# Keys by token turned from their bf16 copy, keys before queries, two banks for values

## The edit

Keys are made before queries. For each key tile, ScalarE makes a bf16 copy `k_near` with the bias in it, besides the tile itself; queries keep their bf16 copy. The keys by token come from four matmuls of `k_near` against a bf16 unit matrix, so VectorE only copies them to bf16. The values by token use two banks in turn. The unit matrix is built once at the start, by GpSimd and VectorE, and one broadcast of a bias is gone.

```diff
-            for n, m in enumerate("qkv"):
+            for n, m in enumerate("kqv"):
...
-                    m, o = "qk"[n // KT], slice(n % KT * P, (n % KT + 1) * P)
+                    m, o = "kq"[n // KT], slice(n % KT * P, (n % KT + 1) * P)
...
-                def by_token(m, j, parts, bank):
-                    steps = [(a, w, k) for k in range(KT) for a, w in ((x_hi, w_hi[m]), (x_lo, w_hi[m]), (x_hi, w_lo[m]))[:parts]]
+                pe.wait_ge(w_split, 6)
+                pe.wait_ge(k_near_made.sem, upto(k_near_made, (c + 1) * KT - 1, KT, turn))
+                for j in range(UNIT):
+                    tokens = slice(j * P, (j + 1) * P)
+                    pe.wait_ge(key_moved.sem, upto(key_moved, c * UNIT + j - 1, UNIT, turn))
+                    for h in range(KT):
+                        last = nc.tensor.matmul(ps_key[:, h * P:(h + 1) * P], k_near[:, s, h, tokens], unit_near[:], start=True, stop=True)
+                    last.then_inc(key_done.sem, 1)
+                    pe.wait_ge(value_moved.sem, upto(value_moved, c * UNIT + j - 2, UNIT, turn))
+                    steps = [(a, w, k) for k in range(KT) for a, w in ((x_hi, w_hi["v"]), (x_lo, w_hi["v"]), (x_hi, w_lo["v"]))]
                     for q, (a, w, k) in enumerate(steps):
-                        last = nc.tensor.matmul(bank[:], a[:, s, k, j * P:(j + 1) * P], w[:, k], start=q == 0, stop=q == len(steps) - 1)
-                    return last
-
-                pe.wait_ge(w_split, 6)
-                for j in range(UNIT):
-                    pe.wait_ge(key_moved.sem, upto(key_moved, c * UNIT + j - 1, UNIT, turn))
-                    by_token("k", j, 1, ps_key).then_inc(key_done.sem, 1)
-                    pe.wait_ge(value_moved.sem, upto(value_moved, c * UNIT + j - 1, UNIT, turn))
-                    by_token("v", j, 3, ps_value).then_inc(value_done.sem, 1)
+                        last = nc.tensor.matmul(ps_value[(c * UNIT + j) % 2][:], a[:, s, k, tokens], w[:, k], start=q == 0, stop=q == len(steps) - 1)
+                    last.then_inc(value_done.sem, 1)
...
-                    bias, scale = (bias_qs, QSCALE) if n < KT else (bias_k, 1.0)
+                    bias, scale = (bias_k, 1.0) if n < KT else (bias_qs, QSCALE)
                     if n < KT:
+                        act.wait_ge(key_done.sem, upto(key_done, (c - 1) * UNIT - 1, UNIT, turn))
+                        nc.scalar.activation(k_near[:, c % 2, n], ps_proj[n % 2][:, 0:CH], ACT.Identity,
+                                             bias=bias[:, n:n + 1]).then_inc(k_near_made.sem, 1)
+                    else:
                         b, at = place(c, turn)
                         wait_apart(act)
-                        nc.scalar.activation(q_near[:, b * KT + n, bass.ds(at, CH)], ps_proj[n % 2][:, 0:CH], ACT.Identity,
-                                             bias=bias[:, n:n + 1], scale=scale).then_inc(near_made, 1)
+                        nc.scalar.activation(q_near[:, b * KT + n - KT, bass.ds(at, CH)], ps_proj[n % 2][:, 0:CH], ACT.Identity,
+                                             bias=bias[:, n - KT:n - KT + 1], scale=scale).then_inc(near_made, 1)
...
-                    nc.vector.tensor_tensor(k_tok[:, slot], ps_key[:], bias_k_row[:], ALU.add).then_inc(key_moved.sem, 1)
+                    nc.vector.tensor_copy(k_tok[:, slot], ps_key[:]).then_inc(key_moved.sem, 1)
...
-                    nc.vector.tensor_tensor(v_out[:, slot], ps_value[:], bias_v_row[:], ALU.add).then_inc(value_moved.sem, 1)
+                    nc.vector.tensor_tensor(v_out[:, slot], ps_value[slot][:], bias_v_row[:], ALU.add).then_inc(value_moved.sem, 1)
```

More of the change, by code:

```diff
@@ L131, in project @@
         bias_q, bias_qs, bias_k = sb("bias_q", [P, KT]), sb("bias_qs", [P, KT]), sb("bias_k", [P, KT])
-        bias_k_row, bias_v_row = sb("bias_k_row", [P, C]), sb("bias_v_row", [P, C])
+        bias_v_row = sb("bias_v_row", [P, C])
         proj = sb("proj", [P, 2, CH])
@@ L138, in project @@
         ones_col = sb("ones_col", [P, 1], BF16)
+        k_near = sb("k_near", [P, 2, KT, CH], BF16)
+        square, unit_near = sb("square", [P, P]), sb("unit_near", [P, P], BF16)
         ps_proj = [ps(f"ps_proj{i}") for i in range(2)]
-        ps_key, ps_value = ps("ps_key"), ps("ps_value")
+        ps_key, ps_value = ps("ps_key"), [ps(f"ps_value{i}") for i in range(2)]
         ps_gram, ps_ksum = ps("ps_gram"), ps("ps_ksum")
-        w_loaded, b_loaded = [sem(f"w{m}_loaded") for m in "qkv"], sem("b_loaded")
-        w_split, ones_set = sem("w_split"), sem("ones_set")
+        w_loaded, b_loaded = [sem(f"w{m}_loaded") for m in "kqv"], sem("b_loaded")
+        w_split, ones_set, square_set = sem("w_split"), sem("ones_set"), sem("square_set")
         x_loaded = [stream(f"x_loaded{i}", 0, 16) for i in range(2)]
@@ L150, in project @@
         parts_stored = [stream(f"parts_stored{i}", 1, 32) for i in range(4)]
-        key_done, key_moved = stream("key_done"), stream("key_moved", 1)
+        key_done, key_moved = stream("key_done", 2 * UNIT), stream("key_moved", 1)
+        k_near_made = stream("k_near_made")
         value_done = stream("value_done", 2 * UNIT)
-        value_moved = stream("value_moved", 1)
+        value_moved = stream("value_moved", 2)
         value_stored = [stream(f"value_stored{i}", 1, 16) for i in range(2)]
@@ L172, in window @@
                     sp.wait_ge(parts_made.sem, upto(parts_made, c * 2 * KT + n, 2 * KT, turn))
-                    hi, lo = (t["q_hi"], t["q_lo"]) if n < KT else (t["k_hi"], t["k_lo"])
+                    hi, lo = (t["k_hi"], t["k_lo"]) if n < KT else (t["q_hi"], t["q_lo"])
                     row = b * C + n % KT * P
@@ L200, in _ @@
             load_x(0, None)
+            nc.gpsimd.memset(square[:], 0.0).then_inc(square_set, 1)
+            pool.wait_ge(square_set, 1)
+            nc.gpsimd.affine_select(out=square[:], in_=square[:], compare_op=ALU.not_equal, fill=1.0, base=0,
+                                    pattern=[[-1, P]], channel_multiplier=1).then_inc(square_set, 1)
             with nc.allow_non_contiguous_dma(reason="512 biases"):
@@ L203, in _ @@
                 pool.dma_start(bias_k[:], t["bk"].rearrange("(k p) -> p k", p=P)).then_inc(b_loaded, 16)
-            pool.dma_start(bias_k_row[:], t["bk"].partition_broadcast(P)).then_inc(b_loaded, 16)
             pool.dma_start(bias_v_row[:], t["bv"].partition_broadcast(P)).then_inc(b_loaded, 16)
@@ L209, in _ @@
         def _(pe):
+            pe.sem_inc(key_done.sem, key_done.open)
             pe.sem_inc(value_done.sem, value_done.open)
             pe.sem_inc(gram_done.sem, gram_done.open)
-            pe.wait_ge(ones_set, 1)
+            pe.wait_ge(ones_set, 2)
             def window(c, turn):
@@ L251, in _ @@
             act.sem_inc(proj_moved.sem, proj_moved.open)
-            act.wait_ge(b_loaded, 64)
+            act.wait_ge(b_loaded, 48)
             nc.scalar.activation(bias_qs[:], bias_q[:], ACT.Copy, scale=QSCALE).then_inc(own_act, 1)
@@ L277, in _ @@
             nc.vector.memset(ones_col[:], 1.0).then_inc(ones_set, 1)
+            dve.wait_ge(square_set, 2)
+            nc.vector.tensor_copy(unit_near[:], square[:]).then_inc(ones_set, 1)
             nc.vector.memset(gram[:], 0.0).then_inc(own.sem, own.one())
@@ L295, in _ @@
                 nc.vector.tensor_tensor(w_lo[m][:], w_raw[:, n], w_hi[m][:].bitcast(F32), ALU.subtract).then_inc(w_split, 1)
-            dve.wait_ge(b_loaded, 64)
+            dve.wait_ge(b_loaded, 48)
             def window(c, turn):
```

## The program it belongs to

```python
q = heads(_conv1x1(x, Wq, bq))      # x: 2 x 512 x 48 x 48, so 2 x 2304 tokens of 512 channels
k = heads(_conv1x1(x, Wk, bk))      # W: 512 x 512, 8 heads of 64
v = heads(_conv1x1(x, Wv, bv))
scores = jnp.einsum('bhnd,bhmd->bhnm', q, k) * DHEAD ** (-0.5)
kth = jax.lax.top_k(scores, TOPK)[0][..., -1:]                      # TOPK = 128
masked = jnp.where(scores >= kth, scores, jnp.finfo(scores.dtype).min)
o = jnp.einsum('bhnm,bhmd->bhnd', jax.nn.softmax(masked, axis=-1), v)
...   # output projection, residual, two more 1x1 convolutions with batch norm
```

## The kernel as it stood

| what | before |
|---|---|
| median of 3 runs (lowest to highest) | 4678.31 us (4674.05 to 4680.01) |
| the profiled execution's own time | 4679.59 us |
| its span | 4677.9 us |
| busy in the span: TensorE, weight loads, VectorE, ScalarE, GpSimd | 88%, 67%, 78%, 68%, 27% |
| mean granted clock of TensorE | 0.958 |
| TensorE busy, 250 to 300 us (inside `project`) | 47.48 of 50 us, clock 1.00 |
| VectorE busy, same stretch | 26.81 us |
| ScalarE busy, same stretch | 9.50 us |

### Profiler output for the unedited kernel

One profiled execution on the slowest core, in us unless ns is written; L12 is line 12 of the kernel. 1 busy time (PEld: TensorE's weight loads), 2 busy tenths in 40 slices (PEclk: granted clock), 3 DMA queues, 4 the chain that ended last, 5 costly groups with the idle time before them and its releaser, 6 DMA issues. The chain is left out here.

```text
span 4677.9 us, 78727 instructions
## 1 busy us (share of the span) xinstructions
PE 4113.5 (88%) x22836; PEld 3144.6 (67%) x22836; DVE 3626.9 (78%) x6897; ACT 3196.6 (68%) x3382; POOL 1274.1 (27%) x3450
## 2 busy tenths in 40 slices
PE   8997699999979999999777999997999679998996
PEld 7884566666656666666555666665665568887996
DVE  5555799999989999999898999998997443335455
ACT  1221799999979999999677999997997234440002
POOL 0000344434433444343333343442442210000000
PEclk9997699999989999999889999998999889998998
DMA  5442112102112020211101012110110752325334
GB/s 175 158 146 65 43 29 48 46 27 48 33 36 48 25 49 25 49 45 29 41 22 43 26 45 49 28 47 22 45 29 12 200 145 110 112 108 178 94 94 175
DMA packets 253461, 321.54 MB, mean 69 GB/s; under 512 B 105936, under 2 KB 237360, under 8 KB 247792
## 3 DMA queue, kind: packets, MB, share of 16 engines
q1 hardware_dynamic: 241168, 286.83, 21.7%
q0 software_dynamic: 4832, 19.40, 1.3%
q10 hardware_dynamic: 6912, 9.44, 0.6%
HBM read 202.04 MB, written 113.54 MB: 67 GB/s over the span
## 5 line engine op out<-in xcount | busy, mean ns | idle before, releaser
L843 ACT ACTIVATE marks<-scores,now 128x2304 fp8e5<-128x2304 f32 x864 | 1909.6, 2210 | 157.0 <-DVE scores L912 136.1
L774 PE MATMUL ps_o<-probs,vals 128*65 128x384 f32 x3456 | 1263.1, 488 | 8.0 <-ACT probs L850 7.9
L740 PE MATMUL ps_s<-keys,q_rows 128*128 128x384 f32 x3456 | 797.3, 367 | 215.5 <-ACT q_cols L861 105.9
L912 DVE TENSOR_SCALAR_CACHE_REDUCE scores<-ps_s 128x1152 f32<-128x1152 f32 x576 | 776.8, 1349 | 93.8 <-PE ps_s L740 93.5
L740 PEld LDWEIGHTS ps_s<-keys,q_rows 128*128 128x128 f32 x3456 | 605.9, 195 | 333.0 <-ACT q_cols L861 147.8
L753 PE MATMUL ps_t<-q_cols,keys 128*128 128x384 f32 x1728 | 787.1, 456 | 14.7 <-issue 14.7
L940 DVE MAX8 segment_top<-low 128x8 f32<-128x576 f32 x1152 | 787.5, 745 | 3.0 <-issue 2.6
L933 DVE SCALAR_TENSOR_TENSOR low<-marks,scores 128x2304 f32<-128x2304 fp8e5 x288 | 735.7, 2554 | 22.7 <-issue 20.5
L850 ACT ACTIVATE probs<-ps_t 128x768 f32<-128x768 f32 x864 | 690.3, 799 | 30.1 <-PE ps_t L764 27.7
L774 PEld LDWEIGHTS ps_o<-probs,vals 128*65 128x65 f32 x3456 | 435.3, 137 | 350.2 <-issue 322.5
L756 PE MATMUL ps_t<-q_cols,keys_one 66*128 66x384 f32 x1728 | 589.1, 341 | 0.0
(11 more groups left out here) (243 smaller groups left out, 6665.2 us busy)
## 6 DMA issues: line engine op xcount, KB each, us to landing
scratch_h<-h SPq DMA_DIRECT2D x16, 2304.0 KB, 7.6
h_raw<-scratch_h SPq DMA_DIRECT2D x192, 192.0 KB, 2.4
q_rows<-scratch_q_hi SPq DMA_DIRECT2D x192, 96.0 KB, 2.4
q_rows<-scratch_q_lo SPq DMA_DIRECT2D x192, 96.0 KB, 2.5
q_cols<-scratch_q_hi SPq DMA_DIRECT2D x192, 96.0 KB, 2.4
x_raw<-in_x POOLq DMA_DIRECT2D x12, 768.0 KB, 5.5
scratch_q_hi<-part_hi SPq DMA_DIRECT2D x48, 192.0 KB, 1.9
scratch_q_lo<-part_lo SPq DMA_DIRECT2D x48, 192.0 KB, 1.9
```

What stands on the lines that cost most here:

```text
L740: last = nc.tensor.matmul(ps_s[:, c, 0:UQ], q_rows[:, u % 2, part, j * P:(j + 1) * P], keys[:, u // UNITS_PER_HEAD % 2, (h * 3 + c) * UQ:( ...
L774: last = nc.tensor.matmul(ps_o[0:D + 1, 0:UQ], vals[:, head, 2 * p + c], probs[:, (u * CHUNK_PAIRS + p) % 2, c], start=p == 0 and c == 0, ...
L843: nc.scalar.activation(marks[:, u % RING * UNIT + j], kept_scores(u, j), ACT.Sign, bias=now[:, u % RING, j, 0:1], scale=-1.0, accum_out=co ...
L912: nc.vector.tensor_scalar(kept_scores(u, j)[:, h * (N // 2):(h + 1) * (N // 2)].rearrange("p (c x) -> p c x", c=3), ps_s[:, :, 0:UQ], 1.0, ...
```

## Expected

TensorE was taken to bound the projection; 0.6 us gained in each of 11 chunks and about 1.7 in the last sum to 8 us, hence 4670 us, range 4662 to 4679.

## On the chip

The edit cost 0.62% of the run time.

The kernel after takes 4709.01 us (median of 6, 4705.48 to 4714.45) against 4679.16 us (6 runs, 4674.05 to 4683.35): 29.85 us more. The ratio is 1.0062 with a 95% interval of 1.0051 to 1.0073. The forecast was 4670 us, so the change went the other way.

The account below looks back on a forecast made before the run.

Parts of the forecast that it names:

- The sum went over the projection alone: Projection: eleven chunks gain 0.6 us each, the last about 1.7; the sum is 8 us, giving 4670 us.
- should change little: VectorE's move of the keys by token: a plain copy out of the bank replaces an addition, with little change.
- Turning costs 0.4 us a group in place of 1.00: Projection on TensorE: four turning matmuls replace four key matmuls, 0.6 us saved per group, 36 groups, 21 us nominal.
- What is saved ahead of the wait for the keys makes the wait longer: First group of each chunk: TensorE already waits 1.26 us for k_tok; time saved ahead of that lengthens the wait.
- the later last move adds 0.6 us: Last tile, queries last: bf16 copy first, own move 0.58 us later, so VectorE's chain and first Gram step start 0.6 us later.
- the gap grows from 1.26 to 2.5 us a chunk: TensorE's idle ahead of the Gram matmuls should grow from 1.26 to about 2.5 us a chunk.
- A chunk gains 0.6 us: Projection: a chunk gains 2 x 0.6 us and loses 0.6, so 0.6 us, 11 times.
- TensorE works at full clock: Projection: TensorE taken as the bound, busy 47.5 of 50 us at full clock in its stretch.
- The way to the other side: Projection: turning between float32 matmuls costs as much as the projection did; some 7 us slower, 4685 us; slower given 0.07.

## Looking back

### Why the prediction was wrong

The main cause of the 29.85 us is not in the projection. The attention stage searches the 128th score of each row from a first guess, and repairs a unit of three tiles of rows in a branch when this has not settled. The change gave the search other first guesses: six units were repaired in place of five, and the stage took 24.8 us longer. One repair holds VectorE, and TensorE behind it, for some 25 us (24.67 us in the last one). With the repairs left out of both kernels, the one after took 4547.83 us and the one before 4550.51 us, so nothing of the loss remained. The guesses moved because the keys by token, from which they are made, were projected from the rounded hi parts before, and are bf16 copies of three-part keys after. With the old projection put back in the new order, the five old repairs came back and the kernel took 4686.70 us; with the kernel before projecting these keys from three parts, the six new ones came, at the same units. That kernel took 4756.2 us, and 49.4 us of the increase came ahead of the attention stage, from the added matmuls.

Point by point:

- *The sum went over the projection alone, and put all stages behind it at no change.* This step failed: of the 30.3 us between the profiled spans, 24.8 us lie in the attention stage, about the wait that one more repair makes. The sum took for granted that all stages behind do the same work, while their work hangs on values that the change rounds in another way. The forecast said of the plain copy that it "should change little"; that holds for its time (0.68 us, as the addition), and the values were not looked at.
- *Turning costs 0.4 us a group in place of 1.00.* Right in kind: 0.28 us.
- *What is saved ahead of the wait for the keys makes the wait longer, and the later last move adds 0.6 us: the gap grows from 1.26 to 2.5 us a chunk.* Right: 2.49 us in most chunks.
- *A chunk gains 0.6 us.* In the one chunk where the clock stayed at full, the period fell from 30.31 to 29.54 us, 0.77 us.
- *TensorE works at full clock.* This step failed as well: it was read from the kernel before, where the idle stretches were 1.26 us, and kept for gaps of twice that. At 10 of the 11 gaps the granted clock went from 1.00 to 0.50, and 18.8 us of full clock were not granted. The Trainium skill says in "TensorE: Matmul & The Clock Gate", section "What's actually happening", that half rate is the default state and that activity releases it. The trace agrees, with 0.50 behind the gaps and 1.00 again further into the dense work. So the attention stage started 5.0 us later in place of 8 us earlier. From the first chunk's gap to the last, ten chunks with nine of the falls took 310.4 us, where ten of 29.54 us would take 295.4; by this estimate the stage would have started some 10 us earlier than before, had the clock stayed at full.
- *The way to the other side was to be a dear turn of the keys, 4685 us.* The turn was cheap, 0.28 us. The time came out above even that, by another way.

By the profiles, 5.0 us up to the attention stage, 24.8 us in it and 0.5 us behind it make up the 30.3 us between the spans. The 5.0 us are less firm as a part of the total: the stages behind the attention stage took between 1043 and 1049 us from trace to trace. That the gap was what took the projection's gain is shown by one more run: with VectorE's split of the next x moved out of the way of the first keys, no gap was left, the clock stayed at 1.00 through the projection, and the kernel took 4667.82 us, less than before in spite of six repairs.

Open: whether such keys bring more repairs on other inputs. One unit left the list and two joined it, and a first guess moved by one part in 16,000 left the list as it was.

### What to carry to other kernels

Before the time of a change is summed, ask whether it alters values, be it in the last bits, and whether anything downstream branches on them: count the runs of the branch's lines in the profile, before and after. Where work is taken off TensorE ahead of a wait, the wait grows and can cost clock on top; move the work that holds up the wait first.

### What the runs showed of the hardware

How often the clock fell went with the length of the gap in this stretch: never in 11 gaps of 1.26 us, in two places with 11 gaps of 1.9 us, at 10 of 11 gaps of some 2.5 us (at 9 of 11 in the trace of the kernel after with the repairs left out), and not at all through the projection where the gap was taken away. A chunk with a fall took 30.87 to 31.17 us (the first one 32.41) where the one without took 29.54: 1.3 to 1.6 us more, above the 1.2 us by which the gap itself had grown.

Of the 24.67 us of a repair, 4.6 us are idle time of VectorE put down to "issue" around its branches (2.07, 1.13 and 1.37 us). The Trainium skill says in "Runtime: NRT & Kernel Launch", section "Instruction fetch mechanics", that a taken branch out of the prefetched stretch has to wait for its instructions. The traces do not bear that out as the cause here: the two instruction queues moved the same 167 and 382 packets in the kernel after with six repairs and with none, and DMA moved nothing in the second and third of these idle stretches. What fills them stays open.
